# Expert rows turned by TensorE, six probability buffers, and another order of the small work in an attention loop

### Which function is being tuned?

```
xn  = layernorm(x)
q, k, v = split(xn @ w_qkv.T)
attn = softmax(causal(q @ k.T / 8)) @ v            # 16 heads
logits = xn @ wr + br ; topk 2 of 4 ; gates = softmax(topk_vals)
y_e = gelu(xn @ w1[e] + b1[e]) @ w2[e] + b2[e]     # e = 0..3
c_e = gelu(b1[e]) @ w2[e] + b2[e] ; c_sum = sum_e c_e
out = x + attn @ w_out.T + sum_k gate_k * (y_sel_k - c_sel_k + c_sum)
```

### What does the change do?

Seven things change, and the front stays as it was. (1) Rows are turned by TensorE: a matmul with an identity into PSUM, evicted by VectorE. For the first expert's nine tiles these are fillers of the attention loop; for the others they stand ahead of set hidden blocks of the expert before. (2) The p ring grows from four to six buffers; two of them move through free memory. (3) The three ScalarE operations that invert the softmax sums are spread over three steps. (4) VectorE runs accumulator copies and masks ahead of the router item of the step. (5) Router items become smaller, and one logits item of full width every third step takes the place of nine half-width ones in ten steps. (6) Fillers are paced by one count over the whole loop, with a due step and a free step each, in place of one count for each pair. (7) The first gathers and some weight loads of GpSimd move to other steps.

```diff
+NP = 6
+P_MOVE = (198, 252)
+I_GATHER = 234
...
+        want = max(0, int(round(total * min(1.0, cum / all_))) - pops, need(i + 7))
+        if i >= 2 and is_first(i - 2):
+            n_a[j], _ = pull(min(2, want))
+        n_b[j], end = pull(want - n_a[j] if i >= 2 and is_last(i - 2) else (want - n_a[j]) // 2)
+        n_c[j], end = pull(want - n_a[j] - n_b[j])
...
+    def p_of(i):
+
+        if i % NP < 4:
+            return p_fix[i % NP]
+        return p_mov[sum(i >= m for m in P_MOVE)][i % NP - 4]
...
-    def sp_rows(s, e_, t, buf):
-        return s.dma_start_transpose(
-            bass.AP(xg[e_ % 2], t * 128, [[8 * XS, 128], [XS, 8], [1, 128]]), buf[:])
...
+    def turned(f, e_, u, hc):
+
+        at_ = {(0, 7): 0, (0, 8): 1, (0, 9): 2, (0, 12): 3, (0, 13): 4, (0, 14): 5, (1, 2): 6, (1, 3): 7, (1, 4): 8}
+        t = at_.get((u, hc), 9)
+        return t if e_ < NE - 1 and t < (9 if f else 8) else None
...
         for t in ts:
             m = rows_before(st.half, e_) + t
             if m >= 3:
-                g.wait_ge(s_xt[m % 3], 16 * (m // 3))
+                g.wait_ge(s_tr, m - 2)
             pool_gather(g, st.tile_q(e_, t), xstB[m % 3], s_gb[m % 3])
...
+            elif kind == "x":
+                ch = gr[2] * 4 + dc
+                m = t.matmul(FB[b][:, dc * 128:(dc + 1) * 128], xstA[gr[1] % 3][:, ch * 128:(ch + 1) * 128],
+                             identb[:], start=True, stop=True)
...
+    def pe_turn(t, st, e_, tile, step):
+
+        f = st.half
+        m = rows_before(f, e_) + tile
+        t.wait_ge(s_gb[m % 3], 16 * (m // 3 + 1))
+        if m >= 2:
+            t.wait_ge(s_xe, m - 1)
...
+        for dc in range(NDC):
+            i = t.matmul(PY[m % 2][:, dc * 128:(dc + 1) * 128], xstB[m % 3][:, dc * 128:(dc + 1) * 128],
+                         identb[:], start=True, stop=True)
+        i.then_inc(s_tr)
...
             for hc in range(16):
+                tile = turned(f, e_, u, hc)
+                if tile is not None:
+                    pe_turn(t, st, e_ + 1, tile, step)
                 b = hc // 4
...
-        if i >= 4:
-            a.wait_ge(s_av, i - 3)
+        if i >= NP:
+            a.wait_ge(s_av, i - NP + 1)
...
+    def act_sums(a, i):
+
+        for d in range(4, 8):
+            k = i - d
+            if 0 <= k < N_ST and is_last(k) and STEPS[k][1] % 2 == 1:
+                m = LAST_N[k] // 2 - 1
+                at_ = {1: (5, 6, 7), 7: (4, 4, 5)}.get(STEPS[k][1], (4, 5, 6))
+                if d == at_[0]:
+                    act_log(a, m, 0)
+                if d == at_[1]:
+                    act_log(a, m, 1)
+                if d == at_[2]:
+                    act_inverse(a, m)
...
+    def dve_turned(v, f, e_, tile):
+        m = rows_before(f, e_) + tile
+        v.wait_ge(s_tr, m + 1)
+        v.tensor_copy(bass.AP(xg[e_ % 2], tile * 128, [[8 * XS, 128], [XS, 8], [1, 128]]),
+                      PY[m % 2].rearrange("p (c t) -> p c t", t=128)).then_inc(s_xe)
...
-        for piece in logits_at(i):
-            dve_logit(v, *piece)
-        if N_LOG <= i < N_LOG + 6:
+        if i % 3 == 0 and i // 3 < len(LOG_PIECES):
+            dve_logit(v, *LOG_PIECES[i // 3])
+        if N_LOG <= i < N_LOG + len(ROUTE):
             dve_route(v, ROUTE[i - N_LOG])
...
+            if j and is_last(i - 2):
+                dve_acc(v, i - 2)
             if i < N_ST and is_last(i):
                 dve_mask(v, i)
-            out, pos = finished(pos, N_A[j])
+            if i < N_ST:
+                dve_item(v, i)
+            out, pos = finished(pos, N_B[j])
```

More of the change, by code:

```diff
@@ L53 @@
 LAST_N = np.cumsum([is_last(i) for i in range(N_ST)]).tolist()
[L56 to L72, removed]
+LOG_PIECES = [(ts, k) for ts in range(NTS) for k in range(NE)]
+ROUTE = ("logits", "max", "cmp", "mask", "gate", "gate2", "gate3")
+LATE = ("cum", "slot", "slot2", "high", "low", "scr", "B0", "B1", "B2", "B3", "B4",
+        "A0a", "A0b", "A1a", "A1b", "A2a", "A2b", "A3a", "A3b")
+N_LOG = 3 * len(LOG_PIECES) - 2
+STEP_LATE = N_LOG + 11
+NP = 6
+P_MOVE = (198, 252)
+I_GATHER = 234
 def tile_groups():
@@ L84, in tile_groups @@
     n_front = len(order)
-    size = {"k": 8, "q": 8, "v": 8, "o": 8, "rank": 1, "list": 16}
-    todo, done, at = [], set(order), [0]
+    size = {"k": 8, "q": 8, "v": 8, "o": 8, "rank": 1, "list": 16, "x": 4}
+    due, free = {}, {}
+    for hp in range(1, NPAIR):
+        for tt in range(4):
+            due[("k", hp, tt)] = PER_PAIR * hp + tt * (2 * tt + 1) + 2 * tt
+            due[("q", hp, tt)] = PER_PAIR * hp + tt * (2 * tt + 1)
+            free[("k", hp, tt)] = free[("q", hp, tt)] = PER_PAIR * (hp - 1) - 2
+    for ts in range(NTS):
+        n = ts // 2
+        due[("v", 1, ts)] = 4 * PER_PAIR + n * (n + 1) // 2 + n + 4
+        free[("v", 1, ts)] = 0
+    todo = sorted(due, key=lambda g: (due[g], g[0], g[2]))
+    total = 8 * len(todo) + 72
+    all_ = sum(step_cost(k) for k in range(N_ST))
+    done, at, soon, now = {}, [None, 0], [], [0]
     n_qk, n_a, n_b, n_c = [[0] * (N_ST // 2 + 1) for _ in range(4)]
@@ L91, in pull @@
         got, end = 0, False
[L92 to L95, removed]
+        while n > 0 and not end:
+            if at[0] is None:
+                if soon:
+                    g = soon.pop(0)
+                else:
+                    ready = [x for x in todo if free[x] <= now[0]]
+                    if not ready:
+                        break
+                    g = ready[0]
+                    todo.remove(g)
+                at[0], at[1] = g, 0
+                order.append(g)
+            at[1] += 1
@@ L96, in pull, with need @@
             n, got = n - 1, got + 1
-            if at[0] == size[todo[0][0]]:
-                done.add(todo.pop(0))
-                at[0] = 0
+            if at[1] == size[at[0][0]]:
+                done[at[0]] = now[0]
+                at[0] = None
                 end = True
         return got, end
[L103 to L109, removed]
+    def need(step):
+        late = [g for g in todo if due[g] <= step]
+        left = size[at[0][0]] - at[1] if at[0] else 0
+        return 8 * len(late) + left if late or at[0] and due.get(at[0], 999) <= step else 0
@@ L110, in tile_groups @@
+    pops, cum, n_list = 0, 0.0, 0
     for j in range(N_ST // 2 + 1):
         i = 2 * j
[L112 to L132, removed]
+        now[0] = i
+        while need(i + 3):
+            got, _ = pull(1)
+            n_qk[j] += got
+            pops += got
         cum += sum(step_cost(k) for k in (i, i + 1) if k < N_ST)
-        if j == (N_LOG + 4) // 2 + 1:
-            todo.insert(1 if todo and at[0] else 0, ("rank",))
+        if i == N_LOG + 6:
+            soon.append(("rank",))
@@ L136, in tile_groups @@
             pops -= 1
-        if 2 * j >= STEP_LATE + len(LATE) and n_list < NE:
-            todo.insert(1 if todo and at[0] else 0, ("list", n_list))
+        if i >= STEP_LATE + len(LATE) and n_list < NE:
+            soon.append(("list", n_list))
             n_list += 1
             pops -= 16
[L141 to L151, removed]
@@ L152, in tile_groups @@
-        pops += n_a[j] + n_b[j] + n_c[j]
[L153 to L160, removed]
+        for b in range(3):
+            if i == I_GATHER + 8 * b + 8:
+                soon += [("x", t, half) for t in range(3 * b, 3 * b + 3) for half in range(2)]
+                pops -= 24
@@ new lines, in tile_groups @@
+        for k in (i - 8, i - 7):
+            if k >= 7 * PER_PAIR and is_last(k) and STEPS[k][1] % 2 == 1:
+                q = STEPS[k][1] // 2
+                for ts in range(4 * q, 4 * q + 4):
+                    for half in range(2):
+                        todo.append(("o", ts, half))
+                        due[todo[-1]], free[todo[-1]] = 999, 0
+        want = max(0, int(round(total * min(1.0, cum / all_))) - pops, need(i + 7))
+        if i >= 2 and is_first(i - 2):
+            n_a[j], _ = pull(min(2, want))
@@ L161, in tile_groups @@
+        n_b[j], end = pull(want - n_a[j] if i >= 2 and is_last(i - 2) else (want - n_a[j]) // 2)
+        n_c[j], end = pull(want - n_a[j] - n_b[j])
+        pops += n_a[j] + n_b[j] + n_c[j]
     n_loop = len(order)
     todo += [("o", ts, half) for ts in range(NTS) for half in range(2)
-             if ("o", ts, half) not in done and ("o", ts, half) not in todo]
-    while todo:
+             if ("o", ts, half) not in done and ("o", ts, half) not in todo and ("o", ts, half) != at[0]]
+    for g in todo:
+        free[g] = 0
@@ L165, in tile_groups, with kq_done @@
+    while todo or at[0]:
         pull(1)
-    return order, size, n_front, n_loop, n_qk, n_a, n_b, n_c
-ORDER, SIZE, N_FRONT, N_LOOP, N_QK, N_A, N_B, N_C = tile_groups()
+    return order, size, n_front, n_loop, n_qk, n_a, n_b, n_c, done
+ORDER, SIZE, N_FRONT, N_LOOP, N_QK, N_A, N_B, N_C, DONE_AT = tile_groups()
 PLACE = {g: n for n, g in enumerate(ORDER)}
+def kq_done(hp):
+    gs = [(x, hp, tt) for x in "kq" for tt in range(4)]
```

(158 more changed lines are left out.)

50 lines of the change are left out of this document (19 added, 31 removed).

### What does the profiler show before the change?

One profiled execution on the slowest core, in us unless ns is written; L12 is line 12 of the kernel. 1 busy time (PEld: TensorE's weight loads), 2 busy tenths in 40 slices (PEclk: granted clock), 3 DMA queues, 4 the chain that ended last, 5 costly groups with the idle time before them and its releaser, 6 DMA issues.

```text
span 1566.3 us, 24076 instructions; the slowest of 8 cores (1563.3 to 1566.3 us)
## 1 busy us (share of the span) xinstructions
PE 1413.3 (90%) x8795; PEld 764.8 (49%) x8904; DVE 455.7 (29%) x756; ACT 609.1 (39%) x845; POOL 325.7 (21%) x303
## 2 busy tenths in 40 slices
PE   4888888867777899999999999999999999999993
PEld 2444444434444445545645645645645645645641
DVE  4566676665232220010041010041010041010041
ACT  3467777765778734303303302302402402402400
POOL 4112122110232322200044010044010043000042
PEclk9999999987999999999999999999999999999997
DMA  9821111043054969996889996889996889925177
GB/s 258 217 79 41 44 53 42 5 132 95 15 110 77 138 100 154 153 119 93 107 148 149 156 143 90 108 136 151 157 152 85 112 136 151 157 34 83 26 111 120
DMA packets 112775, 173.72 MB, mean 111 GB/s; under 512 B 42632, under 2 KB 75528, under 8 KB 111888
## 3 DMA queue, kind: packets, MB, share of 16 engines
q0 software_dynamic: 67760, 131.09, 56.2%
q1 hardware_dynamic: 44896, 41.01, 11.7%
HBM read 191.96 MB, written 54.54 MB: 157 GB/s over the span
## 4 chain that ended last, share of the span: by engine, by line
PE 82%; issue 4%; ACT 4%; DVE 3%; DMA 2%; DVEq 1%; POOL 1%; ACTq 0%; SPq 0%; POOLq 0%
PE SC L865 28%; PE SC L839 15%; PE PF L750 9%; PE PC L839 8%; PE PF L839 8%; PE PC L803 6%; PE SC L778 3%; ACT p L940 3%; PE SC L861 2%; PE SC L750 2%; PE PC L750 2%; DVE nb L1178 1%; DMA xt<-x 1%; DMA xstA<-xn_tm,idx_sb 1%; DVEq L1019 1%
## 5 line engine op out<-in xcount | busy, mean ns | idle before, releaser
L865 PE MATMUL SC<-w2b,h_sb 128*128 128x512 bf16 x2000 | 439.5, 379 | 3.4 <-issue 1.3
L940 ACT ACTIVATE p<-SC,cneg 128x1024 bf16<-128x1024 f32 (+1 forms) x288 | 296.3, 1063 | 124.4 <-PE PC L803 120.9
L865 PEld LDWEIGHTS SC<-w2b,h_sb 128*128 128x128 bf16 x2048 | 199.7, 98 | 243.0 <-issue 3.3
L967 ACT ACTIVATE h_sb<-SC,b_sb 128x364 bf16<-128x364 f32 (+1 forms) x192 | 108.0, 563 | 539.0 <-PE SC L839 539.0
L839 PE MATMUL SC<-xg,w1b 128*128 128x364 bf16 (+1 forms) x1536 | 251.6, 317 | 0.0
L803 PE MATMUL PC<-p,v_sb 128*128 128x256 bf16 (+1 forms) x1152 | 165.8, 272 | 31.3 <-DVE nb L1178 30.7
L839 PEld LDWEIGHTS SC<-xg,w1b 128*128 128x128 bf16 x1536 | 149.9, 98 | 87.0
L803 PEld LDWEIGHTS PC<-p,v_sb 128*128 128x128 bf16 x1152 | 111.2, 99 | 104.1 <-issue 53.3
L750 PE MATMUL PF<-xn_fm,wp 128*128 128x512 bf16 x445 | 131.7, 391 | 22.9 <-issue 9.3
L778 PE MATMUL SC<-q,k 64*128 64x256 bf16 (+1 forms) x1152 | 98.3, 271 | 40.8 <-ACT p L940 39.3
L839 PE MATMUL PF<-xg,w1b 128*128 128x364 bf16 (+1 forms) x768 | 133.7, 317 | 0.0
(11 more groups left out here) (159 smaller groups left out, 990.0 us busy)
## 6 DMA issues: line engine op xcount, KB each, us to landing
w1b<-w POOLq DMA_DIRECT2D x32, 1024.0 KB, 16.9
w2b<-w POOLq DMA_DIRECT2D x32, 1024.0 KB, 23.8
xt<-x SPq DMA_DIRECT2D x16, 512.0 KB, 22.3
xl<-x SPq DMA_DIRECT2D x16, 512.0 KB, 3.3
y<-x SPq DMA_DIRECT2D x16, 512.0 KB, 4.8
y<-xr POOLq DMA_DIRECT2D x16, 512.0 KB, 11.1
wp<-wqk POOLq DMA_DIRECT2D x8, 512.0 KB, 5.2
xn_tm<-xnb POOLq DMA_DIRECT2D x16, 256.0 KB, 9.1
```

Of the source, the lines that this page charges most:

```text
L865: m = t.matmul(pt[:, half * 512:(half + 1) * 512], h_sb[:, hc * CAP + tt * 128:hc * CAP + (tt + 1) * 128], w, start=(hc == 0), stop=(hc == ...
L940: a.activation(p_sb[i % 4][:].rearrange("p (h c) -> p h c", h=2)[:, :, 0:n], SC[i % 3][:].rearrange("p (h c) -> p h c", h=2)[:, :, 0:n], A ...
L967: a.activation(h_sb[:, hc * CAP + st.at[k]:hc * CAP + st.at[k] + st.chunks[k]], PH[i % 4][:, 0:st.chunks[k]], AF.Gelu, bias=b1_sb[:, col:c ...
```

### What were the times without the change?

| what | value |
|---|---|
| time, median of 3 runs | 1567.86 us (1567.49 to 1571.85) |
| the profiled execution's own time | 1567.85 us |
| its span on the slowest core | 1566.3 us |
| PE busy over the span | 1413.3 us, 90% |
| PE busy, 100 to 200 us, 200 to 300 us (attention) | 83.21 us, 83.99 us |
| PE busy, 300 to 400 us | 71.28 us, granted clock 0.88 |
| PE busy, 360 to 380 us | 12.75 us, granted clock 0.74 |
| PE busy, 900 to 1100 us (experts) | 199.31 us, granted clock 1.00 |
| DMA share, 835 to 865 us | 1.04 |
| one weight load of 128x128 for the turning matmuls of the front (PEld, into SC from identb and xnb) | 98 ns |

### Did it help?

Change in run time: +4.5%.

The changed kernel takes 1639.64 us (median) against 1567.67 us before: a ratio of 1.0447, 95% interval 1.0422 to 1.0472. The span of the profiled execution is 1637.7 us against 1566.3 us, 71.4 us longer. It splits at two instructions of TensorE, the first matmul of the experts and the last matmul of all.

A forecast was written before the change was run, and what follows sets the result against it. TensorE was taken to set the end everywhere. The terms summed as 1568 - 50 (loop) + 21 (turning) + 74 (stalls) = 1613 us; the forecast was 1611 us, range 1568 to 1645, slower by over 0.3% given 0.82.

The forecast's parts named there:

- 74 us of stalls: Experts, ahead of hidden block 7: TensorE waits for gathers, some 20 us in the first, 27 us in second and third.
- three readings of the kernel before: Second expert: gathers start at 851.6 us, land 37 us later, about 889 us; block 7 begins at about 861.5 us.
- Turning, mis-sized: Experts: 27 later row tiles cost TensorE 216 matmuls with a weight load each, 98 ns a load, about 21 us.
- The loop, mis-sized: Attention loop: about 50 us saved, from shorter TensorE waits, steadier filler and clock, less the first expert's turning.
- 48 us of two waits of TensorE: Attention loop: some 48 us go from waits for exponentials (38.5 us) and copies that free the accumulator (30.7 us).
- clock and steadier filler: Attention loop: about 8 us more saved by steadier filler and a clock that falls less (0.74 in the weakest stretch).
- the first expert's turning: Attention loop: 72 turning matmuls of the first expert cost some 7 us, taken off the loop's saving.
- the lower clock behind the stalls: Experts: some us of lower clock after each stall, named but left out of the sum.
- The other side: Experts: gathers land within 10 us, no block waits, about 1538 us; faster by over 0.3% given 0.14.

### Why was the prediction right?

**The main cause.** TensorE waited 73.1 us, in three stalls of 18.5, 26.9 and 27.7 us, for the gathers of the rows that it now turns itself. In the second and third expert a gather landed 34 to 37 us after its issue, right behind five weight loads of 1 MB each that GpSimd had put on its queue ahead of it. In the first expert it landed within 8.3 us, but GpSimd sent it only at 618 us, behind sums into y that landed some 34 us after the last was sent; with the first four w2 loads, which had gone out ahead of the last sums, moved behind them, the sums landed within some 8 us. With the issues reordered so that each gather, and these sums, go ahead of those loads, and the same turning and bytes, no such wait was left and the kernel took 1561.53 us, 78 us less than as changed. Before the change, a transposing DMA waited for the same late gathers and TensorE did not: its next use of the rows was most of an expert away. The turning itself bought nothing: with the later experts' rows turned by DMA as before, and the rest as changed, the time was 0.9875 of the kernel before, against 0.9961 for TensorE's turning with the issues reordered.

**Where, and how long.** The prediction put 74 us of stalls ahead of hidden block 7 of the first three experts (the eighth of a step's 16 blocks of w1 matmuls, where the next expert's first tile is turned), some 27 us in two of them and 20 us in the first; measured 73.1 us at those places. It rested on three readings of the kernel before: when the gathers were issued, how long they took to land, and when block 7 would begin. Nothing in the change made them land earlier, so the sum came within 1 us. The Trainium skill's page "DMA: Bandwidth & Descriptors", section "Two DMAs through the same engine are not ordered", says that within one queue of one DMA engine descriptors start in order but are pipelined. The landings agree with a start in order: the first gather landed within 1 us behind the weight load issued just ahead of it, at 895.0 against 894.4 us; no row shows the starts themselves.

**Turning, mis-sized.** The prediction charged 98 ns, the duration of a weight load, for each of the 216 matmuls, 21 us. A tile of eight measured 0.45 us, or 56 ns a matmul: 12.2 us. The loads overlap the matmuls, so the step from one start to the next was the price, not a load's duration. The Trainium skill's page "TensorE: Matmul & The Clock Gate", section "Wait — 56ns, not 53.3ns?", gives 55.6 ns from start to start for 128 columns at the full clock, and the trace agrees with its 56 ns.

**The loop, mis-sized.** The prediction took 50 us off the loop: 48 us of two waits of TensorE (38.5 us for exponentials, 30.7 us for accumulator copies), and 8 us of clock and steadier filler, less the first expert's turning. Those two waits did fall by 53.0 us, to 16.2 us. But the loop ended only 16.7 us earlier; with the experts' rows turned by DMA as before and the loop as changed, the kernel took 1548.06 us, some 19 us under the kernel before. What took it back is read from the waits, not isolated by a run: the waits of fillers for VectorE to empty their one PSUM bank rose from 11.0 to 43.3 us, and a filler's gather added 4.1 us, so that all of TensorE's waits in the loop fell by 22 us only. Of these new waits 11.2 us stand at the first expert's turning matmuls, which were busy for 8.0 us besides; the prediction had charged 7 us for these matmuls and no wait. The clock gave little: 0.93 and 0.90 from 400 to 450 and 450 to 500 us, against 0.97 and 1.00 before, though it rose from 0.88 to 0.97 from 300 to 400 us.

**The sum.** Predicted 1611 us, measured 1639.64 us; the terms of the prediction add up to 1613 us, 26.6 us short. Worked from these terms: the loop gave 33 us less than thought, the turning cost 9 us less, the stalls were 1 us shorter, 6.5 us more went in the experts (6.1 us of it to matmuls at the lower clock behind the stalls, which the prediction named and left out) and the end came 3.7 us sooner. That adds to about 26 us. So the stalls were foreseen in place and size, and the loop's saving, a third of what was thought, is the term that was mis-sized; too high a price for the turning made up for some of it, and the wide range held the rest.

**The other side.** The case for a faster kernel was that the gathers would land within 10 us with no transposes in the queues. Transposes were gone and the landings in the second and third expert stayed at 34 to 37 us; the weight loads were what stood ahead. When the loads were put behind, the kernel did end on the faster side, by 0.4% and not by the 1.9% of that case, since the loop's saving was 17 us and not 50.

### What carries over to other kernels?

Before a wait moves from a DMA queue into the program order of the engine that sets the end, read from issue to landing of what it will wait for, against the time at which that engine gets there: slack that hid 35 us is gone in one edit. A small transfer behind large ones on a queue can take the time of the large ones (here 34 to 37 us behind five weight loads, 10 to 13 us ahead of the w2 loads), so loads with long slack go out behind it, and with a ring of buffers the second round of gathers must be looked at as well as the first. A wait that goes from a loop full of fillers may come back at the fillers' own bank, so count the loop's saving at the end of the loop, not at the wait.

### What did the runs show of the hardware?

Reordering only the first three gathers did not shorten the queue, it moved the stall: it went from 27 us at tile 0 to 18 us at tile 3 in the second expert, and that run was only some 19 us faster than the changed kernel. Nor did removing the transposing DMAs make gathers faster: 34.3 to 35.6 us in the changed kernel against 36.8 to 38.2 us before, in the same place, although the packets of under 512 bytes in the whole kernel fell from 42,632 to 4,616.

After a stall of 27 us TensorE's granted clock stood at 0.50 for the next 5 us and then at 1.00; the first turning took 1.01 us and the next 0.61 us. The three stalls cost 6.1 us more than their length of 73.1 us in this way.

On GpSimd's queue the transfers landed in the order in which they were sent, in the changed kernel's second expert: the four w2 loads at 867.4, 874.8, 881.0 and 886.5 us, the w1 load at 894.4 us and the first gather at 895.0 us.
